# A window-attention and FFN block on 8 cores: block-diagonal channel weights, both heads in one matmul, v gathered by DMA, new orders on every engine

**Profile.** How to read it: one execution, slowest core, us unless ns; L and a number is a source line. 1 busy time by engine, 2 the same in 40 slices (tenths; PEclk the granted TensorE clock), 3 DMA queues, 4 the chain that set the end, 5 groups by cost and what they waited for, 6 DMA issues and landing times.

```text
span 1415.2 us, 64504 instructions; the slowest of 8 cores (1399.8 to 1415.2 us)
## 1 busy us (share of the span) xinstructions
PE 1241.0 (88%) x25990; PEld 790.6 (56%) x25990; DVE 882.4 (62%) x3024; ACT 786.8 (56%) x1487; POOL 337.6 (24%) x586
## 2 busy tenths in 40 slices
PE   0289999899999999999989999999999999999974
PEld 0156566566655656565656565666555565666542
DVE  1445667576667666766666666666666766666652
ACT  0144566566655655566556565655565565566544
POOL 1111212231223123222221222122213212222111
PEclk9999999999999999999999999999999999999975
DMA  1311122122211222121212212121212122111100
GB/s 56 78 41 44 50 54 48 45 53 51 51 46 51 52 48 51 48 56 45 50 48 52 48 46 54 45 52 48 54 45 48 49 47 51 48 49 41 38 25 17
DMA packets 108728, 68.05 MB, mean 48 GB/s; under 512 B 81105, under 2 KB 95665, under 8 KB 108337
## 3 DMA queue, kind: packets, MB, share of 16 engines
q1 hardware_dynamic: 108194, 63.37, 18.2%
q10 hardware_dynamic: 240, 0.57, 0.1%
HBM read 27.25 MB, written 12.58 MB: 28 GB/s over the span
## 4 chain that ended last, share of the span: by engine, by line
PE 84%; issue 7%; DMA 3%; ACT 2%; DVE 1%; SPq 1%; POOL 1%; POOLq 0%; DVEq 0%; ACTq 0%
PE conv_ps L976 16%; PE conv_ps L977 14%; PE wide_ps L1022 5%; PE conv_ps L979 5%; PE wide_ps L1047 5%; PE conv_ps L1000 5%; PE wide_ps L1078 5%; PE conv_ps L1013 5%; PE conv_ps L1106 4%; PE wide_ps L1033 3%; DMA dw_all<-dw_taps 3%; PE wide_ps L1098 3%; PE turn_ps L1007 3%; PE wide_ps L1123 3%; PE turn_ps L1138 3%
## 5 line engine op out<-in xcount | busy, mean ns | idle before, releaser
L976 PE MATMUL conv_ps<-xa,conv_a 128*128 128x448 f16 (+2 forms) x1152 | 403.4, 350 | 1.0 <-DVE xb L841 1.0
L977 PE MATMUL conv_ps<-xb,conv_b 128*128 128x448 f16 (+2 forms) x1152 | 401.6, 349 | 2.1 <-issue 2.1
L925 POOL TENSOR_TENSOR o_sb<-x,fb 96x512 f32<-96x512 f32 x64 | 74.2, 1160 | 789.1 <-DVE fb L806 789.1
L374 ACT ACTIVATE p_sp<-wide_ps 128x512 f32<-128x512 f32 x192 | 100.8, 598 | 230.3 <-PE wide_ps L1022 230.3
L917 POOL TENSOR_SCALAR xn<-xp,ln_r,ln_nb 128x96 f32<-128x96 f32 x256 | 156.0, 622 | 92.6 <-DVE ln_nb L584 92.6
L976 PEld LDWEIGHTS conv_ps<-xa,conv_a 128*128 128x128 f16 x1152 | 115.9, 101 | 86.2 <-issue 17.5
L757 DVE SCALAR_TENSOR_TENSOR x<-conv_ps,mats,xc 96x512 f32<-96x512 f32 x64 | 47.8, 747 | 175.5 <-PE conv_ps L1106 175.5
L917 POOL TENSOR_SCALAR xn<-x_pix,ln_r,ln_nb 128x96 f32<-128x96 f32 x256 | 104.2, 422 | 192.1 <-DVE ln_nb L584 192.1
L977 PEld LDWEIGHTS conv_ps<-xb,conv_b 128*128 128x128 f16 x1152 | 113.4, 98 | 63.9 <-issue 2.5
L418 ACT ACTIVATE h<-wide_ps 128x1536 f16<-128x1536 f32 x64 | 92.8, 1450 | 80.5 <-PE wide_ps L1098 80.5
L1013 PE MATMUL conv_ps<-mats,xn 128*96 128x128 f32 x512 | 82.0, 284 | 48.6 <-POOL xn L917 47.8
(11 more groups left out here) (118 smaller groups left out, 2350.6 us busy)
## 6 DMA issues: line engine op xcount, KB each, us to landing
xp<-x_pix SPq DMA_DIRECT2D x64, 192.0 KB, 3.5
kx<-kn SPq DMA_DIRECT2D x384, 32.0 KB, 2.1
xc<-x_chan SPq DMA_DIRECT2D x64, 192.0 KB, 2.6
out<-o_sb SPq DMA_DIRECT2D x64, 192.0 KB, 2.5
xr<-xa SPq DMA_DIRECT2D x128, 28.0 KB, 1.9
xa<-xa SPq DMA_DIRECT2D x64, 32.0 KB, 1.8
xb<-xa SPq DMA_DIRECT2D x64, 32.0 KB, 1.8
xr<-xa SPq DMA_DIRECT2D x64, 32.0 KB, 1.9
```

The source lines that it names most:

```text
L374: nc.scalar.activation(p_sp[:, s % 2, r, :, :, :].rearrange("p w a n -> p (w a n)"), wide_ps[:, r, :], ACT.Exp).then_inc(done["p_sp"], 1)
L976: mm(dst, conv_a[:, dy + 1, cols(dx)], shifted(xa), start=(k == 0), stop=False)
L977: mm(dst, conv_b[:, dy + 1, cols(dx)], shifted(xb), start=False, stop=False)
```

**Timings so far.**

| what | value |
|---|---|
| median of 3 runs | 1419.71 us |
| profiled execution, its own time | 1417.1 us |
| its span (slowest core) | 1415.2 us |
| spans of the 8 cores | 1399.8 to 1415.2 us |
| granted TensorE clock, core 0 | 0.968 of full |
| TensorE busy | 1241.0 us (88%), 25990 matmuls |
| VectorE busy | 882.4 us (62%) |
| ScalarE busy | 786.8 us (56%) |
| GpSimd busy | 337.6 us (24%) |
| TensorE busy from 60 to 1360 us | 1206.02 of 1300 us |
| chain that ended last | TensorE 84%, issue 7%, DMA 3% |

**Computes.**

```
x = x + conv_attention(layernorm over channels(x))
    qkv = depthwise3x3(qkv_w @ x_windows)          # windows of 8 x 8 pixels, zero padding inside each
    q, k, v -> 6 heads of 16 channels; q and k divided by their norm over the 64 pixels
    attn_ch = softmax(q @ k^T * temperature)       # 16 x 16 for each window and head
    attn_sp = softmax(q^T @ k + rel_bias)          # 64 x 64 for each window and head
    out = proj_w @ ((attn_ch @ v) @ attn_sp) + proj_b
x = x + ffn(layernorm over channels(x))            # 96 -> 384 -> 96, relu, products in 5 exponent and
                                                   # 2 mantissa bits, sums rounded to float16
```

**Patch.**

- weigh_v: v keeps one copy (vn) with the two heads of a pair side by side, and one matmul takes both heads' exps as 128 columns. What comes out holds, for each channel, both heads' results; ScalarE takes the first, scaled by a mask of rows, and VectorE adds the second (second_heads).
- weigh_channels: the 32 x 32 weights are transposed into the diagonal blocks of one zeroed 96 x 96 matrix for each window, by three transposes on VectorE. Eight matmuls take the place of 24.
- turn_v: SyncE gathers the three parts of v in one buffer v_sb by six DMAs, and four full transposes take the place of eight small ones and a large one. qv_sb, kv_sb and v2_sb have two buffers instead of four.
- All five engines have new orders. Taps of the convolution move between the attention steps, turn_qk goes ahead of hidden_layer, hidden_layer also waits for att_sb, and the output of a tile is added and stored a slot later.

```diff
-        qv_sb = sb("qv_sb", [C + PC, XB, PX])
-        kv_sb = sb("kv_sb", [C + PC, XB, PX])
-        v2_sb = sb("v2_sb", [NW // 2 * PC, XB, 2 * NP])
+        qv_sb = sb("qv_sb", [C + PC, 2, PX])
+        kv_sb = sb("kv_sb", [C + PC, 2, PX])
+        v2_sb = sb("v2_sb", [NW // 2 * PC, 2, 2 * NP])
+        v_sb = sb("v_sb", [C, 2, PX])
...
+        def both_heads():
+            return wide_ps[0:C, 0:2, :].rearrange("p h (i a n) -> p (h i) a n", a=2, n=NP)
...
+            def gather_v(n):
+                after(sp, "qv", n)
+                after(sp, "v2", n)
+                after(sp, "kv", n)
+                after(sp, "vps", n - 2)
+                side = n % 2
+                sp.dma_start(v_sb[0:PC, side, :], qv_sb[C:C + PC, side, :]).then_inc(s_v[side], 16)
+                for i in range(NW // 2):
+                    sp.dma_start(v_sb[2 * PC:C, side, i * 2 * NP:(i + 1) * 2 * NP],
+                                 v2_sb[i * PC:(i + 1) * PC, side, :]).then_inc(s_v[side], 16)
+                sp.dma_start(v_sb[PC:2 * PC, side, :], kv_sb[C:C + PC, side, :]).then_inc(s_v[side], 16)
...
                 if live(n):
-                    part_heads(n)
+                    gather_v(n)
                 if live(a):
                     move_thirds(a)
+                if live(n):
+                    part_heads(n)
                 load_chan(m + CB)
...
-                nc.scalar.activation(u_sb[:, :].rearrange("p (w h n) -> p h w n", h=2, n=NP),
-                                     wide_ps[0:C, 0:2, 0:PX // 2].rearrange("p h (w n) -> p h w n", n=NP),
-                                     ACT.Copy).then_inc(done["u_sb"], 1)
+                nc.scalar.activation(per_window(u_sb), both_heads()[:, :, 0, :], ACT.Copy, scale=row_parity[:, 0:1])\
+                   .then_inc(done["u0"], 1)
...
+                if live(g):
+                    eight_bits(g, 2)
                 if live(m):
                     attended(m)
-                if live(g):
-                    eight_bits(g, 2)
+                if live(n):
+                    turned_qk(n)
                 if live(g):
                     hidden_sums(g)
-                if live(n):
-                    turned_qk(n)
-                if live(g):
-                    hidden_bits(g)
-                if live(m):
-                    attended_pixels(m)
                 if live(c):
                     after(act, "cva", c)
                     evacuate(c, 0, qv_sb, "qv", "qsq", "qss")
+                if live(g):
+                    hidden_bits(g)
+                if live(m):
+                    attended_pixels(m)
                 if live(g):
                     network_sums(g, wide_ps[:, 2, :])
...
-                nc.vector.transpose(aT_ch[:, s % 2, :, :].rearrange("p w c -> p (w c)"),
-                                    a_ch[:, :, :].rearrange("p w d -> p (w d)")).then_inc(done["aT_ch"], 1)
+                for r in range(PAIRS):
+                    ch = slice(r * PC, (r + 1) * PC)
+                    nc.vector.transpose(aT_ch[ch, s % 2, :, ch], a_ch[ch, :, :]).then_inc(done["aT_ch"], 1)
...
-                turned = turn_ps[:, 0, 0:NQ * C].rearrange("p (w r a d) -> p w r a d", r=PAIRS, a=2, d=HD)
-                for par in range(2):
-                    nc.vector.tensor_tensor(
-                        vz[:, :, par, :].rearrange("p w (r a d) -> p w r a d", a=2, d=HD)[:, :, :, par, :],
-                        turned[:, :, :, par, :],
-                        rz_sp[:, :, :, par].rearrange("p r w -> p w r").unsqueeze(3)
-                        .to_broadcast([128, NW // 2, PAIRS, HD]), ALU.mult).then_inc(done["vz"], 1)
+                nc.vector.tensor_tensor(
+                    vn[:, :, :].rearrange("p w (h d) -> p (w h) d", d=HD),
+                    turn_ps[:, 0, 0:NQ * C].rearrange("p (h d) -> p h d", d=HD),
+                    rz_sp[:, :, :, :].rearrange("p w r a -> p (w r a)").unsqueeze(2)
+                    .to_broadcast([128, NW // 2 * HEADS, HD]), ALU.mult).then_inc(done["vn"], 1)
+            def second_heads(m):
+                after(dve, "u0", m)
+                nc.vector.scalar_tensor_tensor(per_window(u_sb), both_heads()[:, :, 1, :], row_parity[:, 1:2],
+                                               per_window(u_sb), ALU.mult, ALU.add).then_inc(done["u1"], 1)
...
                 b, a, c, n, s, m, g = units(t)
                 if live(n):
                     sum_squares(n, 0, "qsq", "qss")
-                    sum_squares(n, 1, "ksq", "kss")
-                    clamp_squares(n)
                 if a > 0 and (live(a) or live(g)):
                     for step in range(4):
                         refine(a, step)
-                if live(s):
-                    scale_scores(s)
+                if live(n):
+                    sum_squares(n, 1, "ksq", "kss")
+                    clamp_squares(n)
                 if live(n):
                     refine_norms(n, 0)
                     refine_norms(n, 1)
+                if live(m):
+                    second_heads(m)
                 if live(n):
                     refine_norms(n, 2)
                 if live(s):
+                    scale_scores(s)
                     channel_max(s)
                 if live(n):
                     norm_q(n)
...
                                             ALU.subtract).then_inc(done["xh_lo"], 1)
                 if live(s):
                     channel_weights(s)
+                    spatial_sums(s)
                 if live(m):
                     add_input(m)
                 if live(g):
                     hidden_bias(g)
                 if live(s):
-                    spatial_sums(s)
                     turn_weights(s)
                 setup_between(b, s)
                 if live(s):
...
                     norm_k(n)
                 if live(f):
                     network_bias(f)
+                if live(m):
+                    second_heads(m)
                 if live(s):
...
-                if live(g):
-                    normalise(2, g, lambda j: x1_pix[:, j, :])
                 if live(a):
                     after(pool, "xps1", a - 1)
                     normalise(1, a, lambda j: xp[:, a % XB, j, :])
                 if live(g):
-                    add_residual(g)
+                    normalise(2, g, lambda j: x1_pix[:, j, :])
+                if live(g - 1):
+                    add_residual(g - 1)
             for t in LAST_SLOTS:
                 n, s, m, g, f = last_units(t)
                 if live(n):
                     normalise(2, g, lambda j: x1_pix[:, j, :])
-                if live(f):
...
             def weigh_v(m):
-                after(pe, "vz", m, 2)
+                after(pe, "vn", m)
                 after_latest(pe, ("h16", m - 2), ("p_sp", m, PAIRS))
                 for w in range(NW // 2):
-                    for par in range(2):
-                        for r in range(PAIRS):
-                            for h in range(2):
-                                px = slice(h * NP, (h + 1) * NP)
-                                last = mm(wide_ps[r * PC:(r + 1) * PC, h, w * NP:(w + 1) * NP],
-                                          vz[px, w, par, r * PC:(r + 1) * PC], p_sp[px, m % 2, r, w, par, :],
-                                          start=(par == 0), stop=(par == 1))
+                    for r in range(PAIRS):
+                        for h in range(2):
+                            px = slice(h * NP, (h + 1) * NP)
+                            last = mm(wide_ps[r * PC:(r + 1) * PC, h, w * 2 * NP:(w + 1) * 2 * NP],
+                                      vn[px, w, r * PC:(r + 1) * PC],
+                                      p_sp[px, m % 2, r, w, :, :].rearrange("p a n -> p (a n)"),
+                                      start=True, stop=True)
                 last.then_inc(done["ups"], 1)
             def channel_scores(s):
...
             def spatial_scores(s):
-                after(pe, "u_sb", s - 1)
+                after(pe, "u1", s - 1)
                 biases(s)
                 parted(pe, s)
                 after(pe, "qn", s)
...
             def weigh_channels(m):
-                after_latest(pe, ("p_sp", m + 1, PAIRS), ("u_sb", m))
-                for w in range(NW):
-                    for r in range(PAIRS):
-                        ch = slice(r * PC, (r + 1) * PC)
-                        last = mm(wide_ps[ch, 1, w * NP:(w + 1) * NP],
-                                  aT_ch[ch, m % 2, w % 2 * (NW // 2) + w // 2, :],
-                                  u_sb[ch, w * NP:(w + 1) * NP], start=True, stop=True)
+                if live(m + 1):
+                    pe.wait_ge(done["p_sp"], (m + 1) * PAIRS + 2)
+                after(pe, "u1", m)
+                after(pe, "aT_ch", m, PAIRS)
+                for i in range(NW):
+                    w = i % (NW // 2) * 2 + i // (NW // 2)
+                    last = mm(wide_ps[0:C, 1, w * NP:(w + 1) * NP], aT_ch[:, m % 2, i, :],
```

(108 more changed lines are left out.)

**Forecast.** TensorE, busy for 88% of the span, was taken to bound the kernel. The terms -0.5 -0.5 +0.1 -0.1 +0.4 gave about -0.6 us a tile, 38 us in all: 1382 us, range 1348 to 1414.

**Outcome.** Faster: a run takes 5.9% less time than it did.

The kernel takes 1336.09 us (median of 4 runs, 1336.03 to 1336.85) against 1419.96 us for the kernel before on the same chip: ratio 0.9408, 95% interval 0.9392 to 0.9424. That is 83.9 us or 1.31 us a tile. The forecast was 38 us, that is 1382 us, with 1348 us as its lowest bound. The profiled execution took 1336.09 us, the span of its slowest core is 1334.4 us. Now and then an execution runs in a slower state, in which the cores of one die show a lower granted clock; such executions are left out of all times and ratios here.

The account below looks back on a forecast made before the run.

Parts of the forecast that it names:

- A good half of these stops go, 0.5 us a tile.: TensorE's stops without a releaser ahead of channel_scores (41.1 us) and weigh_v (19.4 us): a good half go, 0.5 us a tile.
- Turning v: 0.5 us a tile less.: turn_v on TensorE: four full transposes take at most 0.49 us instead of 0.77; with the tile-shape switch gone, 0.5 us less.
- weigh_channels: 0 to 0.2 us a tile more.: weigh_channels on TensorE: as many columns streamed, larger weights loaded one after the other, 0 to 0.2 us more a tile.
- weigh_v: 0.1 us a tile less.: weigh_v on TensorE: the same columns streamed with half the weight loads, 0.1 us less a tile.
- Waits for att_sb, 0.3 to 0.5 us a tile.: hidden_layer on TensorE waits for att_sb, behind ScalarE's three exps and four copies, 0.3 to 0.5 us a tile.
- VectorE's extra work, 1.5 us a tile, is mostly hidden.: VectorE gets about 1.5 us more work a tile, mostly hidden.
- The way to the other side: second_heads delays scores, ScalarE's 8-bit cast output_layer, over 1 us a tile; stops stay: about 1435 us; chance of slower 0.17.

**Why the prediction was too small.**

The change makes the kernel 83.9 us faster (1420.0 to 1336.1 us), 1.31 us a tile; 0.6 us a tile, 1382 us in all, was forecast. The main cause of the gain is that TensorE seldom stands still for its own instructions now: such stops fell from 77.1 us to 8.5 us. Of these stops 62 of 63 before and all 16 after end 1.2 to 1.6 us after a block of TensorE's instructions has landed. Two parts of the change bring the fall together. With the matmul burst of weigh_v put back to 48 matmuls alone, the new kernel took 1389.8 us and had 45.4 us of stops; with the convolution taps put back alone, it took 1403.3 us, with 43.3 us of stops and 37.6 us of waits for VectorE. In the old kernel the tap order alone took the stops to 36.2 us, but brought only 17.5 us of time.

- *"A good half of these stops go, 0.5 us a tile."* This is the step that failed: 68.6 us went, 1.07 us a tile. The place was right, the size was not, in three ways. The forecast counted the 60.5 us ahead of channel_scores and weigh_v, while 16.6 us more stood elsewhere, 12.1 of them in the spatial scores. Of the 60.5 us it let half go, and 52.9 went. And it credited only the smaller number of records, while the new tap order, which it did not count here, took 41 us of stops away in the old kernel by itself. What the stops are was not said either. TensorE gets its instructions in blocks of 125 pairs of weight load and matmul, and a stop ends 2.5 to 2.7 us after a block's transfer started; it has to live on what it still holds until then, 54 pairs at the median before (0 to 116) and 79 after (60 to 101). The densest 125 pairs took 1.19 us before and take 3.59 us after, so at nearly every transfer what is left lasts long enough: 62 of 208 transfers ended in a stop before, 16 of 166 after.
- *Turning v: 0.5 us a tile less.* Right: 0.77 to 0.34 us in the traces, and output_layer beside it 0.09 us less; with turn_v put back alone the kernel took 1366.3 us, 30.2 us or 0.47 us a tile more. The Trainium skill, "TensorEngine Tiling (Array Packing)", section "Key Properties", says that a change of tiling mode drains TensorE; the 0.09 us agree with it but don't prove it.
- *weigh_channels: 0 to 0.2 us a tile more.* Right in sign, too small: 1.03 to 1.38 us, and 1311.7 us with the small matmuls put back alone, 24.4 us or 0.38 us a tile. The 16 records with 96-column weights and 64 columns to stream came every 0.086 us, while four transposes with 96 columns to stream, half as many again, came every 0.083 us. So the streamed columns don't set this pace. That the weight loads set it is likely, but no run shows it.
- *weigh_v: 0.1 us a tile less.* Nearly: an undisturbed one took 0.98 us before and 0.82 us after from its first to its last matmul.
- *Waits for att_sb, 0.3 to 0.5 us a tile.* Right that it waits, wrong in the reason, and too large by the list: 60 waits, 10.1 us in all or 0.16 us a tile, while turn_qk with the gap behind it went from 0.66 to 1.00 us. The forecast had ScalarE late with att_sb behind its exps and copies. In 63 of 64 tiles ScalarE stood idle ahead of att_sb until weigh_channels was done; att_sb then takes 0.59 us, and turn_qk covers nearly all of that. This term came out too large and that of weigh_channels too small, so that they partly cancel, by luck.
- *VectorE's extra work, 1.5 us a tile, is mostly hidden.* Right: it was 122 us or 1.9 us a tile more, and the waits for second_heads are 8.7 us, 3 in all. It is hidden only because five taps stand ahead of weigh_v: with four of them taken away these waits were 37.6 us.
- *The way to the other side* (second_heads holds back the scores, the stops stay, about 1435 us) is in effect the kernel with the taps put back: 1403.3 us. Its own terms, 1 us of waits and no stop less, would have given 0.5 us a tile more, 1452 us.

With the measured sizes the sum would be -1.07 -0.47 +0.38 -0.16 and +0.16 to +0.34, that is -1.0 to -1.2 us a tile. The rest, 0.15 to 0.3 us, is in no term and stays open; the steps of the convolution, which the forecast left alone, took 0.17 us less a tile.

**What to carry to other kernels.**

A stop on TensorE with no releaser, in or right behind a run of small matmuls, is worth a look at the instruction queue. If it ends a fixed time after a block of instructions landed, see how fast the densest block's worth of matmuls is used up, and spread the run or halve its instructions. Here the kernels in which a block lasted 3.6 us had 6 to 9 us of stops, those in which it lasted 1.2 to 2.2 us had 36 to 77. Moving large matmuls in front of such a run helps twice when another engine is late there, but takes cover from the place they came from. Judge each merge of small matmuls by itself: the block-diagonal one cost 24 us inside a change that gained 84, and where it stood its fewer instructions saved no stop.

**What the runs showed of the hardware.**

- TensorE's instructions came in packets of 16.4 KB, 125 load and matmul pairs apart (25990 pairs, 208 packets before). After a stop it went on 1.4 to 1.5 us after the landing and 2.4 to 2.7 us after the start of the transfer (medians of the kernel before, the kernel after and the six variants).
- From the start of one transfer to a stop that the next one ended, TensorE began 213 to 234 pairs (medians of the same eight kernels; 168 to 272 in all), a little under two blocks.
- Whether such a stop shows depends on where a block boundary falls. In the kernel with weigh_v split and its heads rotated, a tile has 369 pairs, nearly three blocks, and the stops came once a tile from 126 to 451 us, then not at all until 676 us, then again.
- weigh_v in 48 matmuls took 0.98 us before, and 1.06 us (0.97 at best) in the new kernel, when neighbours went to different parts of the array, and 1.24 us when pairs of neighbours went to the same part.
